# A four-stage block on one core: one written-out order, weights split in place, spare banks for the second group, the ramp on TensorE, and float32 attention products

## The chip, the cores and the metric

One Trainium2 chip, one core of it in use. Its engines are TensorE (PE; its weight loads are shown apart as PEld), VectorE (DVE), ScalarE (ACT), GpSimd (POOL) and SyncE (SP, which here issues every DMA). The metric is the device time of one execution in microseconds. The profiled execution has a span, from its first to its last instruction, and a time of its own, which is a little longer.

## The reference

`x` is 16 sequences of 128 tokens by 256 features, `ctx` a context of the same shape. Four residual stages follow one another; each takes a layer norm (LN) of the running `x`.

```
x = x + tanh(g_xattn[0]) * wkv(w, u, layernorm(x), ctx)              # a scan over time with two states
x = x + tanh(g_ffn[0])   * relu(ln(x) @ sign(up).T * up_scale) @ sign(down).T * down_scale * output_scale
q, k_new, v_new = ln(x) @ wq.T, ln(x) @ wk.T, ln(x) @ wv.T            # attention over [ctx, new], 128 + 128 keys here
x = x + tanh(g_xattn[1]) * (softmax(q @ [ctx, k_new].T / 16) @ [ctx, v_new]) @ wo.T
x = x + tanh(g_ffn[1])   * (shared_expert(ln(x)) + sum over the 3 best of 7 experts of p_e * expert_e(ln(x)))
expert(x) = (silu(x @ W1) * (x @ Wg)) @ W2                            # 256 x 256 each
```

The reference's key cache and value cache are both `ctx`. All data are float32.

## The kernel before

The 16 sequences are taken in eight groups of two (512 token-feature columns in a tile of 128 partitions). For one group the stages are: **wkv** (layer norm 0, transpose `ktr`, two exponentials, two scans, reciprocal, transpose back `ytr`, giving `x1`), **FFN** (layer norm 1, transpose `ltr1`, four pairs of up and down products with a relu between), **attention** (layer norm 2, `ltr2`, q, k, v, `score`, softmax, transpose of the probabilities `ptr`, `pv`, transpose `otr`, `wo`, giving `x3`) and **experts** (layer norm 3, `ltr3`, router logits, then for each of eight experts `h1`, `h2` and `out`).

TensorE multiplies in the reduced type float32r. To keep float32 precision each product is made of three: every operand is split into a high part (a rounding copy, on ACT) and a low part (a subtraction, on POOL or DVE), and hi·hi, lo·hi and hi·lo are accumulated. A 256 by 256 product over a group is so 12 matmuls of 128 rows by 256 columns. `weights_by_tokens` and `tokens_by_weights` issue such twelves, and `accumulate` (line 406 in the profile) every matmul but the transposes.

The engines are synchronised by semaphores alone. The order on each is set by tables of slots, `AT` in the main passages and `START_AT` in the first two. A passage of 25 slots works at three groups at once: experts of group g, attention and FFN of group g+1, wkv of group g+2. Passages 1 to 5 are one loop (`Fori`) in the program. The names that matter below are `at["..."]` for a slot, and `s["..."]` for a semaphore.

At the start, 36 pieces of weights of 256 KB come through a ring of seven buffers (`RING`, `load_piece`): eight are turned into signs on DVE (`sign_piece`), 28 are split on ACT and POOL (`split_piece`, lines 633 and 852), and a piece's DMA waits until the piece seven before it has been split. Layer norm ends with four small POOL instructions (`add_eps`, `rstd`, lines 782 to 790). The wkv stage adds a ramp in time, `-t * max(w, 0)`, to the normalised x on POOL (line 814) before `ktr`.

All PSUM work of the stages ahead of the experts goes through three banks, `side0` to `side2`, whichever group it is for, except that the first group's FFN uses the experts' banks. The experts' five others are `h1_0`, `h1_1`, `h2_0`, `h2_1` and `expert_out`. The wait that stands ahead of the single bank `expert_out` in each `out` product is

```python
                        pe.wait_ge(s["acc_done"], NE * g + d)
```

## Time and profile before

| | |
|---|---|
| median of 3 runs | 518.97 us (518.77 to 519.84) |
| the profiled execution: its own time | 519.55 us |
| its span | 517.7 us, 10208 instructions |
| PE busy, weight loads busy | 453.4 us (88%), 441.8 us (85%) |
| DVE, ACT, POOL busy | 358.9 us, 242.3 us, 262.4 us |
| DMA | 20.53 MB, 39 GB/s over the span |

The span's slices are 12.9 us each. A matmul's own duration in the profile includes its passage through the array, so the pace of a row of matmuls is read from the distance of their starts. The line numbers are those of the kernel before.

### The profile page before, as it was taken

To read this page: it belongs to the slowest core of one execution; us is meant where nothing else is said; L and a number is where in the kernel's file an instruction comes from. 1 tells how busy PE (TensorE), PEld (TensorE's weight loads), DVE (VectorE), ACT (ScalarE), POOL (GpSimd) and SP (SyncE) were. 2 spreads that over 40 slices of the span, in tenths; PEclk is the share of its full clock that TensorE was granted. 3 is DMA by queue.
4 is the path that set the end of the run, shared out by engine and by line. 5 is a ranking of instruction groups with operands and counts; after the bars stand their busy time and mean duration, and the time that the engine had idled before them with its cause. 6 is when DMAs were issued, how large, how long until landed. Compare 5 with 4: busy or idle time off the path is not lost.

```text
span 517.7 us, 10208 instructions
## 1 busy us (share of the span) xinstructions
PE 453.4 (88%) x3680; PEld 441.8 (85%) x3680; DVE 358.9 (69%) x790; ACT 242.3 (47%) x496; POOL 262.4 (51%) x321
## 2 busy tenths in 40 slices
PE   0056463999999999999999999999999999999996
PEld 0045352999999999999999999999999999999896
DVE  4773662499748977697769965997489765666654
ACT  2247554634464445734563456344654445343231
POOL 2469797555455624582457435553456234513132
PEclk9997696799999999999999999999999999999999
DMA  5435254001100110011000200011001000000000
GB/s 162 144 102 163 82 170 134 1 1 43 42 21 1 42 42 22 0 41 41 0 20 14 63 5 20 0 41 41 20 0 41 0 21 2 1 2 19 2 1 20
DMA packets 26760, 20.53 MB, mean 40 GB/s; under 512 B 2928, under 2 KB 26736, under 8 KB 26736
## 3 DMA queue, kind: packets, MB, share of 16 engines
q1 hardware_dynamic: 26736, 20.21, 13.3%
q8 instruction: 14, 0.23, 0.2%
q14 instruction: 10, 0.08, 0.0%
HBM read 18.11 MB, written 2.10 MB: 39 GB/s over the span
## 4 chain that ended last, share of the span: by engine, by line
PE 49%; POOL 21%; issue 19%; DVE 5%; ACT 3%; DMA 1%; SPq 1%; POOLq 0%; DVEq 0%; ACTq 0%
PE h L406 20%; PE side L406 15%; PE expert_out L406 11%; POOL gated_lo L798 5%; POOL moe_lo L852 4%; PE side L397 3%; POOL hid_lo L803 2%; POOL p_state L814 2%; POOL rstd_f L788 2%; POOL kl L841 1%; ACT xfn L638 1%; POOL rstd_f L790 1%; DMA gates_raw<-in_output_scale 1%; POOL rstd_w L788 1%; DVE q_state L1033 1%
## 5 line engine op out<-in xcount | busy, mean ns | idle before, releaser
L798 POOL TENSOR_TENSOR gated_lo<-work,gated_hi 128x512 fp32r<-128x512 f32 x64 | 82.8, 1294 | 97.6 <-ACT gated_hi L623 97.6
L406 PE MATMUL h<-xmh,moe_hi 128*128 128x256 f32 x512 | 84.7, 288 | 2.7 <-ACT cmp L627 2.0
L406 PE MATMUL h<-xmh,moe_lo 128*128 128x256 f32 x512 | 82.1, 282 | 0.0
L406 PE MATMUL h<-xml,moe_hi 128*128 128x256 f32 x512 | 82.0, 282 | 0.0
L406 PEld LDWEIGHTS h<-xmh,moe_hi 128*128 128x128 f32 x512 | 70.2, 191 | 4.4 <-issue 4.2
L406 PEld LDWEIGHTS h<-xml,moe_hi 128*128 128x128 f32 x512 | 70.3, 191 | 0.0
L406 PEld LDWEIGHTS h<-xmh,moe_lo 128*128 128x128 f32 x512 | 70.2, 190 | 0.0
L803 POOL TENSOR_TENSOR hid_lo<-hid,hid_hi 128x512 fp32r<-128x512 f32 x32 | 41.5, 1297 | 55.5 <-ACT hid_hi L633 55.3
L992 DVE SCALAR_TENSOR_TENSOR work<-expert_out,wgt,work 128x256 f32<-128x256 f32 x112 | 48.9, 478 | 15.6 <-PE expert_out L406 13.8
L997 DVE SCALAR_TENSOR_TENSOR work<-work,h 128x512 f32<-128x512 f32 x64 | 43.4, 678 | 14.0 <-ACT work L617 14.0
L617 ACT ACTIVATE work<-h 128x512 f32<-128x512 f32 x64 | 38.0, 594 | 31.4 <-PE h L406 31.3
L623 ACT ACTIVATE gated_hi<-work 128x512 fp32r<-128x512 f32 x64 | 40.0, 626 | 24.8 <-DVE work L1002 24.7
L1002 DVE TENSOR_TENSOR work<-work,h 128x512 f32<-128x512 f32 x64 | 44.0, 687 | 7.8 <-PE h L406 1.2
L406 PE MATMUL expert_out<-moe_hi,gated_hi 128*128 128x256 f32 x256 | 43.4, 291 | 1.7 <-DVE work L992 1.7
L638 ACT ACTIVATE xfn<-x,rstd_f 128x256 f32<-128x256 f32 x32 | 17.5, 594 | 57.3 <-POOL rstd_f L790 57.3
L406 PE MATMUL expert_out<-moe_lo,gated_hi 128*128 128x256 f32 x256 | 41.0, 282 | 0.0
L406 PE MATMUL expert_out<-moe_hi,gated_lo 128*128 128x256 f32 x256 | 41.0, 282 | 0.0
L406 PEld LDWEIGHTS expert_out<-moe_hi,gated_hi 128*128 128x128 f32 x256 | 34.6, 189 | 2.1 <-issue 2.1
L406 PEld LDWEIGHTS expert_out<-moe_hi,gated_lo 128*128 128x128 f32 x256 | 35.1, 188 | 0.0
L406 PEld LDWEIGHTS expert_out<-moe_lo,gated_hi 128*128 128x128 f32 x256 | 35.0, 189 | 0.0
L652 ACT ACTIVATE hid<-side,up_col 128x256 f32<-128x256 f32 x56 | 23.6, 477 | 14.7 <-PE side L406 14.7
L1033 DVE RECIPROCAL q_state<-q_state 128x128 f32<-128x128 f32 x32 | 29.0, 928 | 0.0
(191 smaller groups left out, 917.0 us busy)
## 6 DMA issues: line engine op xcount, KB each, us to landing
xw<-in_x SPq DMA_DIRECT2D x8, 256.0 KB, 2.9
vT<-in_ctxT_in SPq DMA_DIRECT2D x16, 128.0 KB, 2.4
ctxT_a<-in_ctxT_in SPq DMA_DIRECT2D x16, 128.0 KB, 2.4
ctx_a<-in_ctx_in SPq DMA_DIRECT2D x8, 256.0 KB, 3.0
more_raw<-in_W SPq DMA_DIRECT2D x8, 256.0 KB, 2.9
out<-work SPq DMA_DIRECT2D x8, 256.0 KB, 2.2
work<-in_W SPq DMA_DIRECT2D x6, 256.0 KB, 3.1
more_raw<-in_Wg SPq DMA_DIRECT2D x4, 256.0 KB, 2.8
```

Source lines behind the costliest of these rows:

```text
L406: last = nc.tensor.matmul(dst, a, b, start=(part == 0 and i == 0), stop=(part == parts - 1 and i == len(steps) - 1), skip_group_check=True)
L617: nc.scalar.activation(act_buf[:, e % 2], bank_h1[e % 2][:], ACT.Tanh, scale=0.5).then_inc(s["tanh_done"], 1)
L623: nc.scalar.activation(flat(gated_hi[:, e % 2]), act_buf[:, e % 2], ACT.Copy).then_inc(s["ghi_ready"], 1)
L638: last = nc.scalar.activation(dst[:, b], src[:, b], ACT.Identity, scale=rv[:, 1, b:b + 1], bias=rv[:, 2, b:b + 1])
L652: last = nc.scalar.activation(hid[:, p % 2, k * N:(k + 1) * N], hidden_bank(f, p)[:, k * N:(k + 1) * N], ACT.Relu, scale=up_col[:, 2 * p + ...
L798: nc.gpsimd.tensor_tensor(flat(gated_lo[:, e % 2]), act_buf[:, e % 2], flat(f32(gated_hi[:, e % 2])), ALU.subtract).then_inc(s["glo_ready" ...
L803: nc.gpsimd.tensor_tensor(flat(hid_lo[:, p % 2]), hid[:, p % 2], flat(f32(hid_hi[:, p % 2])), ALU.subtract).then_inc(s["hid_lo_ready"], 1)
L852: nc.gpsimd.tensor_tensor(lo, ring[n % RING], f32(hi), ALU.subtract).then_inc(s["split_lo_done"], 1)
L992: last = nc.vector.scalar_tensor_tensor(acc[:, b], bank_out[:, b * D:(b + 1) * D], wgt[:, b, e:e + 1], (x23 if e == 0 else acc)[:, b], ALU ...
L997: nc.vector.scalar_tensor_tensor(act_buf[:, e % 2], act_buf[:, e % 2], 1.0, bank_h1[e % 2][:], ALU.add, ALU.mult).then_inc(s["act_done"], 1)
L1002: nc.vector.tensor_tensor(act_buf[:, e % 2], act_buf[:, e % 2], bank_h2[e % 2][:], ALU.mult).then_inc(s["gated_ready"], 1)
L1033: nc.vector.reciprocal(part, part).then_inc(s["den_inv"], 1)
```

## The change

What it does:

- **Order.** The slot tables, the passages and the loop are gone. One table `AT` gives every operation of every group a place (a tick, 0 to 1551), and each engine's program is written out over the ticks. Nothing is looped any more: TensorE's listing grows from 502 rows to 930, POOL's from 181 to 210.
- **Weights.** Each raw piece is loaded into the memory of its own low part and split there (`sb_raw`). The ring is gone, and no DMA of a weight waits for anything. Signs are taken by ACT in one instruction for each piece instead of two on DVE.
- **Banks.** For group 1, `ktr`, `ytr`, `ltr1`, up and down use the experts' banks, and its FFN is placed ahead of the first expert.
- **Ramp.** POOL's addition is gone; four matmuls of two rows by 128 columns add it to the transposed x in PSUM.
- **Attention.** `score`, `pv` and `wo` are one float32 product each where they were three float32r ones: 12 matmuls become 4 of 256 columns, 8 of 128 columns and 4 of 256 columns. `pv` is computed transposed, so `otr` is gone, and the division by the row sum moves behind `wo`. The splits of q, k, v, the context, the probabilities and the attention's output are gone: ACT keeps one copy for each of q, k, v, the probabilities and the output.
- **Router.** Logits come out with tokens on partitions: 12 matmuls of 8 columns in place of 6 of 256 columns and 2 transposes. Some small instructions are merged; the shared expert comes first and not last.
- **Others.** The product `ea * v` moves from DVE to POOL; the low parts of the first group's hidden layer are made by DVE; x, x1 and x23 have two buffers each; `act_buf` shares memory with `gated_lo`, so `tanh` of an expert waits for the `out` two before.

```diff
-HI_AT = (13, 13, 17, 22, 23, 25, 25, 29, 29, 29, 29, 29, 30, 32, 33, 34, 34, 40, 40, 40, 43, 44, 44, 44, 44, 44, 45, 48)
-LO_AT = (12, 15, 18, 22, 23, 25, 28, 31, 32, 32, 36, 36, 37, 37, 37, 37, 39, 39, 39, 39, 40, 44, 45, 45, 46, 47, 47, 48)
...
+    "moe_lo": (102, 108, 113, 119, 123, 128, 133, 139, 144, 149, 154, 158, 162, 167, 191, 199, 207, 216, 221, 226,
+        228, 234, 236, 240),
...
+def due(op, tick):
+
+    return [n for n, at in enumerate(AT[op]) if at == tick]
...
+        def sb_raw(name, shape):
+
+            with nc.sbuf_tensor(name + "_raw", shape, F32) as raw:
+                pass
+            return sb(name, shape, F32R), raw
...
+        second = 1
+
+        def ktr_bank(g):
+            return bank_h2[0] if g == second else side[0]
...
+        def up_bank(f, p):
+            return bank_h1[p % 2] if f <= second else side[2]
...
-            def load_piece(n):
-
-                if n >= RING:
-                    if n - RING < SIGNS:
-                        sp.wait_ge(s["sign_done"], n - RING + 1)
-                    else:
-                        sp.wait_ge(s["split_lo_done"], n - RING - SIGNS + 1)
-                sp.dma_start(ring[n % RING], pieces[n]).then_inc(landed[n % RING], 16)
...
+                for n in due("ld_moe", tick):
+                    e, i = divmod(n, 3)
+                    sp.dma_start(moe_raw[:, e, i], rows_of(experts[e][i])).then_inc(s[f"ld_moe{e}"], 16)
...
+                    for c in range(C):
+                        for b in range(G):
+                            part = ktr_bank(g)[:, (c * G + b) * P:(c * G + b + 1) * P]
+                            nc.tensor.transpose(part, xwn[:, b, c * P:(c + 1) * P], ident[:])
+                            last = nc.tensor.matmul(part, w_row[:, c * P:(c + 1) * P], t_row[:], start=False, stop=True,
+                                                    skip_group_check=True)
...
-                    for i, (query, keys) in enumerate(((qh, kh), (ql, kh), (qh, kl))):
...
+                    accumulate([(side[2][:, b * 2 * T:(b + 1) * 2 * T], query(f)[:, c, b * P:(b + 1) * P], keys[:, :, c, b])
+                                for b in range(G) for c in range(C)], 0, 1).then_inc(s["score"], 1)
...
+                    accumulate([(side[0][:, c * N + b * P:c * N + (b + 1) * P], values[:, part, b, c * P:(c + 1) * P],
+                                 prob_t(f)[:, part, b]) for c in range(C) for b in range(G) for part in range(2)], 0, 1
+                               ).then_inc(s["pv_done"], 1)
...
+                    accumulate(tokens_by_weights(side[1], att_t(f), wo), 0, 1).then_inc(s["wo_done"], 1)
...
+                for n in due("sign_up", tick):
+                    act.wait_ge(s[f"ld_up{n}"], 16)
+                    nc.scalar.activation(up_sign[:, :, n * D:(n + 1) * D], up_raw[:, :, n * D:(n + 1) * D],
+                                         ACT.Sign).then_inc(s["up_signed"], 1)
...
+                for n in due("moe_lo", tick):
+                    e, i = divmod(n, 3)
+                    pool.wait_ge(s["moe_hi_done"], n + 1)
+                    nc.gpsimd.tensor_tensor(moe_lo[:, e, i], moe_raw[:, e, i], f32(moe_hi[:, e, i]),
+                                            ALU.subtract).then_inc(s["moe_lo_done"], 1)
```

**Order on POOL at the start.** POOL's queue before, from the middle of the start: `rstd_f` with `mv_f` is the layer norm 2 of group 0, `rstd` with `mv` the layer norm 1 of group 1, `moe_lo` the low part of an expert's weight, `eb` and `p_state` the wkv of group 1.

```order
L852 TENSOR_TENSOR moe_lo<-more_raw,moe_hi 128x512
L782 TENSOR_TENSOR rstd_f<-mv_f,eps 128x2
L783 TENSOR_TENSOR rstd_f<-mv_f,minus_one 128x2
L788 TENSOR_TENSOR rstd_f<-rstd_f,minus_half 128x2
L790 TENSOR_TENSOR rstd_f<-rstd_f 128x2
L852 TENSOR_TENSOR moe_lo<-work,moe_hi 128x512 x2
L852 TENSOR_TENSOR moe_lo<-more_raw,moe_hi 128x512
L818 TENSOR_TENSOR eb<-eb,vT 128x512
L845 TENSOR_TENSOR vl<-ctx_a,vh 128x512
L822 TENSOR_TENSOR p_state<-p_state,eb 128x512
```

The same stretch of POOL's queue in the changed kernel, from the end of layer norm 1 of group 0 to the end of layer norm 2 of group 0 (the second `rstd`) and beyond (`ea` is the product moved from DVE).

```order
L789 TENSOR_TENSOR rstd<-mv,rstd 128x4
L828 TENSOR_TENSOR moe_lo<-moe_lo_raw,moe_hi 128x512 x14
L781 TENSOR_TENSOR rstd<-mv,eps 128x2
L833 TENSOR_TENSOR ea<-ea,vT 128x512
L785 TENSOR_TENSOR rstd<-rstd,minus_half 128x2
L837 TENSOR_TENSOR eb<-eb,vT 128x512
L789 TENSOR_TENSOR rstd<-mv,rstd 128x4
L841 TENSOR_TENSOR p_state<-p_state,eb 128x512
L828 TENSOR_TENSOR moe_lo<-moe_lo_raw,moe_hi 128x512
```

Before, only the first three of the experts' low parts stand ahead of layer norm 2 of group 0; now fourteen of the 24 do, and two large products stand between its three small instructions.

**Order on TensorE at the start.** TensorE's queue before, around the first expert: `side0<-ident,xfn` is `ltr3` of group 0, `side2<-xh,up_sign` the first up product of group 1, `h1_0` and `h2_0` are the first expert.

```order
L406 MATMUL side1<-att_hi,hid_lo 128x256 x4
L397 MATMUL side2<-ident,ea 128x128 x4
L406 MATMUL side2<-xh,up_sign 128x256 x4
L406 MATMUL side2<-xl,up_sign 128x256 x4
L397 MATMUL side0<-ident,xfn 128x128 x4
L406 MATMUL h1_0<-xmh,moe_hi 128x256 x4
```

The same place in the changed kernel: `side1<-wo` is the output product of group 0's attention, `up_sign` and `down_sign` rows are group 1's FFN, `side0<-ident,xn2` is `ltr3` of group 0.

```order
L455 MATMUL side1<-wo,gated_lo_raw 128x256 x4
L455 MATMUL h1_1<-xh,up_sign 128x256 x4
L455 MATMUL h1_1<-xl,up_sign 128x256 x4
L455 MATMUL h1_0<-xh,up_sign 128x256 x4
L455 MATMUL h1_0<-xl,up_sign 128x256 x4
L455 MATMUL h2_0<-down_sign,hid_hi 128x256 x4
L455 MATMUL h2_0<-down_sign,hid_lo 128x256 x4
L455 MATMUL h1_1<-xh,up_sign 128x256 x4
L455 MATMUL h1_1<-xl,up_sign 128x256 x4
L455 MATMUL h2_0<-down_sign,hid_hi 128x256 x4
L455 MATMUL h2_0<-down_sign,hid_lo 128x256 x4
L449 MATMUL side0<-ident,xn2 128x128 x4
```

All of group 1's up products and three of its four down products now stand ahead of the first expert; before it was one up product.

**Order on TensorE in a main passage.** Attention before, with experts' products between: v, then `score` in three parts, one expert's `h1`, `ytr`.

```order
L406 MATMUL side0<-att_hi,xl 128x256 x4
L406 MATMUL side2<-kh,hid_hi 128x256 x4
L406 MATMUL side2<-kh,hid_lo 128x256 x4
L406 MATMUL side2<-kl,hid_hi 128x256 x4
L406 MATMUL h1_1<-xmh,moe_hi 128x256 x4
L406 MATMUL h1_1<-xmh,moe_lo 128x256 x4
L406 MATMUL h1_1<-xml,moe_hi 128x256 x4
L502 MATMUL side1<-ident,ea 128x128 x4
```

The changed kernel: v, `score` in one, `ytr`, one expert's `h2` (and further on `side0<-xl_raw,values 128x128 x8` for `pv` and `side1<-wo,hid_hi_raw 128x256 x4`, with an expert's product between them).

```order
L455 MATMUL side0<-att_hi,xl 128x256 x4
L455 MATMUL side2<-keys,hid_hi_raw 128x256 x4
L486 MATMUL side1<-ident,ea 128x128 x4
L455 MATMUL h2_0<-xmh,moe_hi 128x256 x4
L455 MATMUL h2_0<-xmh,moe_lo 128x256 x4
L455 MATMUL h2_0<-xml,moe_hi 128x256 x4
```

The count of matmuls falls; their type is float32, and independent products still stand between the steps of the chain.

## Rows read from the trace of the kernel before

**Rows 1.** The page: busy time, span in 40 slices (tenths), an instruction queue.

```profile
PE 453.4 (88%) x3680; PEld 441.8 (85%) x3680; DVE 358.9 (69%) x790; ACT 242.3 (47%) x496; POOL 262.4 (51%) x321
...
PE   0056463999999999999999999999999999999996
...
POOL 2469797555455624582457435553456234513132
...
q8 instruction: 14, 0.23, 0.2%
```

**Rows 2.** Stretches: length, busy of PE, PEld, DVE, ACT, POOL, clock, DMA, GB/s.

```profile
0.00:90.40 90.40, 34.81 (x184) 28.80 (x184) 49.23 (x97) 40.12 (x81) 61.52 (x86) 0.86 0.47 137
...
140.00:200.00 60.00, 59.59 (x503) 58.89 (x502) 45.97 (x105) 30.65 (x63) 30.62 (x39) 1.00 0.08 23
...
320.00:380.00 60.00, 59.58 (x503) 58.73 (x502) 45.96 (x107) 31.08 (x67) 30.71 (x36) 1.00 0.07 22
...
480.00:517.70 37.70, 32.27 (x266) 31.75 (x266) 20.82 (x48) 9.10 (x17) 10.34 (x8) 1.00 0.02 8
```

**Rows 3.** The chain in the loop, first and last repeat: start, length, what.

```profile
172.82 1.42 PE h L406 x12
...
393.30 1.43 PE h L406 x12
```

**Rows 4.** Order of time on PE in the loop: start, time, what.

```profile
301.32 0.63 PE L406 MATMUL h<-xmh,moe_hi 128*128 128x256 f32 x4
301.79 0.63 PE L406 MATMUL h<-xmh,moe_lo 128*128 128x256 f32 x4
...
311.17 0.60 PE L397 MATMUL side<-ident,xfn 128*128 128x128 f32 x4
311.53 0.60 PE L406 MATMUL expert_out<-moe_hi,gated_hi 128*128 128x256 f32 x3
...
320.33 0.29 PE L459 MATMUL expert_out<-ident,cmp 8*128 8x8 f32 x2
320.55 0.62 PE L406 MATMUL h<-xmh,moe_hi 128*128 128x256 f32 x3
```

**Rows 5.** A group on PE: shapes, count, busy, mean ns, idle before.

```profile
L459 PE MATMUL expert_out<-ident,cmp 8*128 8x8 f32 x16 | 2.3, 213 | 0.0
```

**Rows 6.** The chain over the start, in order of time.

```profile
6.19 5.46 DMA gates_raw<-in_output_scale
...
12.94 1.86 POOL p_state L814 x2
14.93 1.10 PE side L397 x4
...
30.62 0.48 POOL rstd L790
...
52.86 0.21 POOL rstd_f L790
...
78.06 4.89 POOL moe_lo L852 x4
...
86.78 2.04 PE side L406 x8
...
90.45 5.46 PE h L406 x24
```

**Rows 7.** Groups of instructions on POOL: busy, mean ns, idle before.

```profile
L852 POOL TENSOR_TENSOR moe_lo<-more_raw,moe_hi 128x512 fp32r<-128x512 f32 x14 | 18.7, 1346 | 2.9 <-ACT moe_hi L633 2.9
...
L818 POOL TENSOR_TENSOR eb<-eb,vT 128x512 f32<-128x512 f32 x8 | 16.6, 2071 | 6.8 <-DVE q_state L1019 6.8
```

**Rows 8.** Order of time at the end: start, time, what, idle before.

```profile
511.48 0.88 DVE L992 SCALAR_TENSOR_TENSOR work<-expert_out,wgt,work 128x256 f32<-128x256 f32 x2 [0.75 <-PE expert_out L406]
...
512.50 0.72 PE L406 MATMUL expert_out<-moe_hi,gated_hi 128*128 128x256 f32 x4 [1.06 <-DVE work L992]
...
515.12 0.37 SPq L342 DMA_DIRECT2D out<-work  x1
```

More of the change, by code:

```diff
@@ new lines, in hidden, with hidden_free, relu_through @@
+        def hidden(n):
+            i = n % 2
+            if n in (2, 3):
+                return gated_hi[:, i], gated_lo[:, i], act_buf[:, i]
+            return hid_hi[:, i], hid_lo[:, i], hid[:, i]
+        def hidden_free(n):
+            return max(n - 3, 0) if n < 6 else n - 1
+        own_relu = [n for n in range(NG * PAIRS) if n not in (1, 3)]
+        other_relu = [1, 3]
+        def relu_through(eng, n):
+            wait(eng, "relu_done", sum(k <= n for k in own_relu))
+            wait(eng, "relu_b_done", sum(k <= n for k in other_relu))
@@ new lines, in _ @@
+                for n in due("dn", tick):
+                    f, p = divmod(n, PAIRS)
+                    if f == 0:
+                        pe.wait_ge(s["dn_signed"], p + 1)
+                    if p == 0 and f > second:
+                        pe.wait_ge(s["x3_ready"], f)
+                    for i, (part, ready) in enumerate(zip(hidden(n), ("hid_hi_done", "hid_lo_done"))):
+                        pe.wait_ge(s[ready], n + 1)
+                        last = accumulate([(dn_bank(f)[:, b * D:(b + 1) * D], part[:, k * N + b * P:k * N + (b + 1) * P],
+                                            down_sign[:, 2 * p + k]) for k in range(2) for b in range(G)],
+                                          2 * p + i, 2 * PAIRS)
+                    last.then_inc(s["dn_done"], 1)
@@ L720, in layer_slot @@
-                if slot == at["exp_p_done"]:
-                    act.wait_ge(s["negmax_ready"], f + 1)
+                    wait(act, "pv_done", f)
+                    copy(flat(values[:, 1]), side[0][:], "vc", scale=-1.0)
+                for f in due("expp", tick):
+                    act.wait_ge(s["maxed"], f + 1)
+                    wait(act, "rowinv", f)
                     for b in range(G):
@@ L771, in _ @@
-            with act.Fori(1, NG - 2) as g:
-                passage(g, True, True, True)
-            passage(NG - 2, True, True, False)
-            passage(NG - 1, True, False, False)
+                                                    bias=row_max[:, b:b + 1], accum_out=row_sum[:, b:b + 1])
+                    last.then_inc(s["expp"], 1)
+                for f in due("pt_copy", tick):
+                    act.wait_ge(s["ptr"], f + 1)
+                    act.wait_ge(s["v_done"], f + 1)
+                    copy(flat3(prob_t(f)), side[1][:], "pt_copied")
@@ new lines, in _ @@
+                for f in due("r_exp", tick):
+                    act.wait_ge(s["r_step"], router_step(f, "r_max"))
+                    wait(act, "r_step", router_step(f - 1, "weighted"))
+                    for b in range(G):
+                        last = nc.scalar.activation(expo[:, b], logit[:, b], ACT.Exp, bias=red[:, 0, b:b + 1],
+                                                    accum_out=red[:, 1, b:b + 1])
+                    last.then_inc(s["r_exp"], 1)
+                for n in due("tanh", tick):
+                    act.wait_ge(s["h1_done"], n + 1)
+                    wait(act, "out_done", n - 1)
+                    nc.scalar.activation(act_buf[:, n % 2], bank_h1[n % 2][:], ACT.Tanh, scale=-0.5).then_inc(s["tanhed"], 1)
@@ L885, in _ @@
[L885 to L894 removed]
+            last.then_inc(s["consts"], 1)
```

1587 lines of the change are left out of this document (746 added, 841 removed), and 52 rows, old and new, of the table AT.

## The prediction

> **What bounds the kernel now.** I read the page first. TensorE is busy for 88% of the span, at nine tenths or more in every slice but the last from the eighth on, and far below that in the seven slices ahead of it [rows 1]. So there are two regimes, and they are priced apart.
>
> In the loop TensorE is the bound: in a stretch of 60 us it is busy for 59.6, while DVE is at 46, ACT and POOL at 31 [rows 2]. Its pace is read from starts. Four matmuls of 256 columns begin every 0.47 us, 0.1175 each; four float32 transposes take 0.36, and the three matmuls behind them last 0.60 where three take 0.63 - 0.1175 = 0.51, so 0.11 each; the two 8-wide transposes of the logits take 0.22 [rows 4]. The same place of the loop comes back after (393.30 - 172.82) / 4 = 55.1 us [rows 3]. A group is 460 matmuls by the code: 430 x 0.1175 + 28 x 0.11 + 0.22 = 53.8 us of pure work. Each repeat waits 1.3 us. Nothing that relieves DVE, ACT or POOL can give more than that here.
>
> At the start, to 90.4 us, TensorE has issued 184 matmuls, 156 of them of 256 columns [rows 2]: 18.3 + 3.1 = 21.4 us of work. The first expert begins at 90.45 [rows 6]. In the chain there, POOL's subtractions for weights stand ahead of what the path needs (4.9 us of `moe_lo` end at 82.95, just ahead of layer norm 3), and the up product of group 1 (86.78) stands ahead of `ltr3` [rows 6]. POOL is busy for 61.5 of 90.4 us [rows 2].
>
> The span is so 90.45 + (8 x 53.8 - 21.4 = 409.0) + waits, and 517.7 leaves 18.2 us of waits: 2.6 at the first expert, whose 24 matmuls take 5.46 us where full pace takes 2.8 [rows 6]; 7.8 in six repeats; from the last product's wait for the bank (1.06) [rows 8] and what follows its end (about 3.5) 4.6; and 3.2 elsewhere.
>
> **The change in the main passages.** 388 matmuls of a group (experts, FFN, q, k, v) stay, 45.6 us. The rest was 42 x 0.1175 + 28 x 0.11 + 0.22 = 8.2 us. It becomes 24 transposes (2.64), four ramp matmuls, 12 logits of 8 columns, and 16 float32 products. The ramp matmuls and the logits load 128 weight columns and stream few: nearest is the 8-wide transpose at 0.11, ends 0.08 and 0.1175; I take 0.11, 1.8 us for the sixteen. If such short float32r products were made in four passes it would be up to 0.47 each, 16 x 0.36 = 5.8 us more for a group.
>
> A float32 product that is no transpose does not occur in the trace. Below, the nearest row is the float32r matmul of the same shape, 0.1175. Above, the kernel itself makes float32 of three float32r products and leaves out lo·lo; a full one has four parts, 4 x 0.1175 = 0.47. I take 0.45 for 256 columns, near the upper end, since hardware that keeps the full precision has to make these parts. For 128 columns the ends are 0.11 and 4 x 0.11 = 0.44. Four passes of half the columns would be 0.235. How much the weight loads add is what I am least sure of: two 8-wide matmuls last 0.29 us together [rows 4] and one 0.213 on the mean [rows 5], so the second began 0.08 after the first and a load of 128 columns needs no more than that. A load for each of four passes gives 0.32, a load for each half of the weights stays hidden; I take 0.27.
>
> The Trainium skill, in FP8 and Floating Point Precision under TensorE Precision Notes, says that true FP32 takes four passes through the array; no row here shows it. By that price, with 0.1175 a pass, the eight products of 256 columns cost 3.76 us a group.
>
> So the rest is 8 x 0.45 + 8 x 0.27 + 1.8 + 2.64 = 10.2 us, against 8.2: **+1.9 us a group, +15.4 us in all**, a group at 55.8. With the ends of the float32 prices it is 6.2 to 11.7, that is -16 to +28 us over eight groups. All of it is on the path, since TensorE is full there.
>
> Against it stands what waits less. The attention loses its low parts on DVE and its `otr`, which are under other groups' products anyway, so I cost that at nothing; the cover is TensorE's queue, with one expert product (1.4 us) or more between the steps, and without it about 2 us of each chain would show. `ea * v` goes to POOL (a like product takes 2.07 [rows 7]); POOL at half load hides it. `tanh` now waits for the `out` two experts before; an expert is 36 matmuls, 4.2 us, so that `out` is long over. The loop's turn disappears. I leave 1.1 of the 1.3 us of waiting a repeat, 6.6 for 7.8. Written-out code has to be fetched: the fetches are 0.23 MB on a queue at 0.2% [rows 1], and the DMA share is 0.08 [rows 2], so nothing.
>
> **The change at the start.** `norm0` stood behind ACT's wait for the gates, landed at 11.65; now it stands ahead, and POOL's ramp addition (1.86) is gone, so `ktr` can begin near 9 instead of 14.93 [rows 6]. But the exponentials now stand behind the gates' `tanh` and two signs of 0.6 each: about 12 instead of 16. Behind, `ea * v` on POOL in a row (2.07 for 0.68) gives some back. The scale of layer norm 1 of group 0, ready at 31.1 [rows 6], I put at 28.
>
> Then POOL is the path: 14 `moe_lo` x 1.346 = 18.8 [rows 7], then layer norm 2 with `ea` and `eb` products between, 0.2 + 2.07 + 0.7 + 2.07 + 0.2 = 5.2: ready at 52.0, against 53.07 [rows 6]. The FFN of group 0 is faster (up products 3 us earlier, low parts on DVE), but its cover is POOL's queue, and the gain is lost there. What it is late for is only layer norm 2.
>
> From there to the first expert it was 90.45 - 53.07 = 37.4 us. Gone, as I read the steps of that stretch: 3.5 of the `moe_lo` wait (POOL reaches the last low part at about 52 + 10 x 1.346 + 4 = 69), 3.2 behind group 1's up product, 2.3 of `otr` and its copies, about 3.4 of low parts, queued weight splits on ACT and the third part of `score`. Added: 16 float32 products for 36, 5.8 - 4.2 = 1.6. This leaves 26.6: **first expert at 78.5**, ends 73 and 87. By then TensorE has done 156 x 0.1175 + 52 x 0.11 + 5.8 = 29.8 us of work, 8.4 more, since group 1's FFN lies ahead. The weights' 36 pieces no longer wait; at the 137 GB/s with a share of 0.47 of the start [rows 2] the engines can move 290, so 10.5 MB are in by about 40 us, ahead of POOL.
>
> **Sum.** 78.5 + (8 x 55.8 - 29.8 = 416.6) + waits. Of the waits 2.6 at the first expert become 1.3 (TensorE is busy just ahead of it), the repeats 6.6, the end stays 4.6, elsewhere 1.6: 14.1. Span 509.2; the profiled execution's own time was 1.85 above its span and the median 0.6 below that: **510 us**.
>
> **The rivals.**
> - *Weight loads bound the float32 products* (the other side). If each pass waits for a load as slow as a transpose's step, `pv` costs 0.44 a product and the others 0.47: (0.17 + 0.02) x 8 x 8 = 12 us more, **522**, slower than before. For it: float32 transposes of 128 columns take 0.11 and not half of 0.1175 [rows 4]. Against: the 0.08 above. It decides from 1.1 us a group over my sum, `pv` at 0.41.
> - The Trainium skill, TensorE: Matmul & The Clock Gate, LDWEIGHTS, gives a load of P columns P / 1.2 ns, 107 ns for 128. It would bind every 128-column pass and make this rival true; the 0.08 above speaks against it.
> - *The start doesn't shrink.* POOL has about 34 us of splits, which no edit shortens; if its order delays layer norms 2 and 3 as before, the first expert begins at 90 and the time is 510 + 11 = **521**. For it: the fourteen splits ahead of layer norm 2. Against: POOL has no split left behind 69 us.
> - *Float32 products are cheap*, two passes: 0.235 and 0.11 give -3.0 us a group, **486**. Against: it would be the precise product for less than the kernel pays for three parts.
> - *Short float32r products are dear*: somewhere in the 5.8 us a group above; half of it gives **533**.
>
> **How the numbers follow.** Forecast 0.52 (its own range 501 to 518); weight loads 0.20; start unmoved 0.09; cheap 0.06; short products dear 0.04; and a start shorter than forecast, first expert at 70 or before, 0.09 (about 501). A median of this kernel tells about 0.2%, 1 us, from no change. Faster: most of the forecast (0.50), cheap, short start, and a fifth of the second and third: 0.70. Slower: 0.25. Same: 0.05. Range: with 486 and 533 left out, **498 to 523**.
>
> **What the profile would show.** The first `h1` near 78; a repeat of the passage at 56.9 us (below 55 for cheap float32, 58.5 for the weight loads); starts of `score`'s products 0.45 apart and of `pv`'s 0.27; POOL without a gap from 28 to 52 and layer norm 2 behind it; the last `moe_lo` near 69, no matmul of an expert waiting for it. I am wrong if TensorE shows gaps in the main passages beyond 1.5 us a group, or if the order lets a chain run dry of cover.

## The result and the profile after

The changed kernel takes **517.19 us** (median of 20 runs, 514.87 to 519.17), the kernel before 519.77 in the same session (20 runs, 518.4 to 520.6). The ratio is 0.9944, 95% interval 0.9931 to 0.9957. So the change gives 0.56%, 2.6 us, where 9 us (1.7%) were forecast: the sign holds and the time lies in the range, but less than a third of the gain is there. The profiled execution took 515.61 us, 1.6 below the median, with a span of 513.7.

The page of the changed kernel, with the rows that answer to [rows 1]:

```profile
PE 467.0 (91%) x3680; PEld 452.3 (88%) x3680; DVE 315.3 (61%) x698; ACT 235.8 (46%) x484; POOL 229.7 (45%) x264
...
PE   2063689999999999999999999999999999999996
...
POOL 2799975423453344514553254514551352222331
...
q8 instruction: 30, 0.49, 0.4%
```

TensorE is now the busier by 13.6 us and everything else has less to do. Stretches, with the columns of [rows 2]:

```profile
0.00:83.80 83.80, 41.62 (x240) 35.11 (x240) 45.62 (x96) 47.06 (x95) 60.37 (x86) 0.92 0.50 150
140.00:200.00 60.00, 60.00 (x486) 58.68 (x485) 39.36 (x88) 27.82 (x60) 25.47 (x28) 1.00 0.07 23
```

In the main passages TensorE has no idle time at all, against 0.41 of 60 us before, and DVE falls from 46.0 to 39.4 [rows 2]. Where the time goes instead is seen in the order of time on PE, in the passage that comes back every repeat:

```profile
289.62 1.95 PE L455 MATMUL side<-xl_raw,values 128*128 128x128 f32 x16
...
292.84 1.89 PE L455 MATMUL side<-wo,hid_hi_raw 128*128 128x256 f32 x8
...
308.29 0.27 PE L476 MATMUL side<-ident,p_state 128*128 128x128 f32 x1
308.49 0.32 PE L477 MATMUL side<-t_row,w_row 2*128 2x128 f32 x1
308.74 0.33 PE L476 MATMUL side<-ident,p_state 128*128 128x128 f32 x1
...
310.02 0.32 PE L477 MATMUL side<-t_row,w_row 2*128 2x128 f32 x1
310.27 0.74 PE L455 MATMUL side<-down_sign,hid_hi 128*128 128x256 f32 x4
...
315.17 0.65 PE L455 MATMUL h<-xmh,moe_hi 128*128 128x256 f32 x4
315.65 0.64 PE L455 MATMUL h<-xmh,moe_lo 128*128 128x256 f32 x4
316.12 0.65 PE L455 MATMUL h<-xml,moe_hi 128*128 128x256 f32 x4
...
318.05 0.50 PE L455 MATMUL expert_out<-gate_hi,xmh 128*128 128x8 f32 x4
318.41 0.59 PE L455 MATMUL expert_out<-gate_lo,xmh 128*128 128x8 f32 x4
318.86 0.59 PE L455 MATMUL expert_out<-gate_hi,xml 128*128 128x8 f32 x4
```

Each float32 product is two records: `wo`'s four are eight records, 0.2155 us apart in the trace, so 0.43 for a product; the eight of `pv` are sixteen records some 0.112 apart, 0.22 for one. Four logits take 0.45, 0.11 each. But `ktr`, four transposes and four ramp matmuls in turn, lasts from 308.29 to 310.27: 1.98 us for eight instructions, 0.25 each, where [rows 4] had 0.36 for four transposes. The ramp matmuls are the only ones here with two rows (`2*128`); all others have 128. And four products of an expert begin every 0.48 us, not every 0.47. The same place comes back at 251.10, 308.29 and 365.48: a repeat of 57.19 us. Every repeat below is that of this steady part.

The start, in the order of time on PE:

```profile
54.41 1.11 PE L449 MATMUL side<-ident,xn 128*128 128x128 f32 x4 [10.86 <-ACT xn L639]
57.57 1.11 PE L486 MATMUL h<-ident,ea 128*128 128x128 f32 x4 [2.05 <-DVE ea L961]
58.34 1.20 PE L455 MATMUL side<-gated_hi,att_hi 128*128 128x256 f32 x4
...
64.19 1.89 PE L455 MATMUL side<-keys,gated_hi_raw 128*128 128x256 f32 x8
66.05 0.66 PE L449 MATMUL expert_out<-ident,ea 128*128 128x128 f32 x4
...
81.83 0.30 PE L476 MATMUL side<-ident,p_state 128*128 128x128 f32 x1 [0.56 <-DVE xml L871]
...
83.84 0.74 PE L455 MATMUL h<-xmh,moe_hi 128*128 128x256 f32 x4
```

The first expert begins at 83.84, 6.6 us earlier than before and 5.3 later than forecast. Three things stand out: the transposes of y of group 1 stand ahead of q and wait 2.05 us for DVE; `ktr` of group 2 stands ahead of the first `h1` and takes 2.0; and POOL's path, below, is slower than it was.

```profile
27.89 10.37 POOL L828 TENSOR_TENSOR moe_lo<-moe_lo_raw,moe_hi 128x512 fp32r<-128x512 f32 x8
39.18 1.29 POOL L828 TENSOR_TENSOR moe_lo<-moe_lo_raw,moe_hi 128x512 fp32r<-128x512 f32 x1 [0.92 <-ACT moe_hi L634]
40.92 8.47 POOL L828 TENSOR_TENSOR moe_lo<-moe_lo_raw,moe_hi 128x512 fp32r<-128x512 f32 x5 [0.45 <-ACT moe_hi L634]
...
49.51 1.25 POOL L833 TENSOR_TENSOR ea<-ea,vT 128x512 f32<-128x512 f32 x1
...
53.04 0.19 POOL L789 TENSOR_TENSOR rstd<-mv,rstd 128x4 f32<-128x4 f32 x1
```

### The profile page after: what moved, and what is told of

Same layout as the page of the kernel before. It is cut to its first block, busy times and chain, and to the rows that moved or that the text cites. A ratio compares the mean times of both kernels' runs of the same rounds, so it can differ in the third digit from the quotient of the medians.

```text
span 513.7 us, 9898 instructions
## 1 busy us (share of the span) xinstructions
PE 467.0 (91%) x3680; PEld 452.3 (88%) x3680; DVE 315.3 (61%) x698; ACT 235.8 (46%) x484; POOL 229.7 (45%) x264
## 4 chain that ended last, share of the span: by engine, by line
PE 88%; DVE 3%; POOL 2%; ACT 2%; issue 2%; DMA 1%; SPq 1%; DVEq 0%; ACTq 0%
PE h L455 38%; PE side L455 24%; PE expert_out L455 20%; PE side L449 2%; POOL moe_lo L828 1%; PE side L477 1%; DMA gates_raw<-in_output_scale 1%; PE side L476 1%; PE side L486 1%; PE side L568 1%; DVE q_state L950 1%; DVE ea L958 1%; DVE ea L961 0%; DVE x L1092 0%; DVE down_row L919 0%
## 5 line engine op out<-in xcount | busy, mean ns | idle before, releaser
L849 POOL TENSOR_TENSOR gated_lo<-gated_lo_raw,gated_hi 128x512 fp32r<-128x512 f32 x64 | 87.8, 1372 | 130.2 <-ACT gated_hi L634 129.5
L634 ACT ACTIVATE gated_hi<-gated_lo_raw 128x512 fp32r<-128x512 f32 x66 | 41.6, 631 | 71.0 <-DVE gated_lo_raw L1077 65.9
L1072 DVE SCALAR_TENSOR_TENSOR gated_lo_raw<-gated_lo_raw,h 128x512 f32<-128x512 f32 x64 | 43.4, 678 | 40.7 <-ACT gated_lo_raw L770 40.5
L1092 DVE SCALAR_TENSOR_TENSOR x<-expert_out,wgt,x 128x256 f32<-128x256 f32 x112 | 48.7, 476 | 31.6 <-PE expert_out L455 30.7
L770 ACT ACTIVATE gated_lo_raw<-h 128x512 f32<-128x512 f32 x64 | 38.0, 594 | 62.9 <-PE h L455 42.6
L1077 DVE TENSOR_TENSOR gated_lo_raw<-gated_lo_raw,h 128x512 f32<-128x512 f32 x64 | 43.6, 681 | 22.4 <-PE h L455 21.8
L846 POOL TENSOR_TENSOR hid_lo<-hid_lo_raw,hid_hi 128x512 fp32r<-128x512 f32 x28 | 37.9, 1355 | 42.4 <-ACT hid_hi L634 42.3
L781 POOL TENSOR_TENSOR rstd<-mv,eps 128x2 f32<-128x2 f32 x24 | 4.6, 190 | 78.4 <-DVE mv L867 78.4
L828 POOL TENSOR_TENSOR moe_lo<-moe_lo_raw,moe_hi 128x512 fp32r<-128x512 f32 x24 | 32.7, 1388 | 1.4 <-ACT moe_hi L634 1.4
```

Source lines behind the costliest of these rows:

```text
L634: nc.scalar.activation(dst, src, ACT.Copy, scale=scale).then_inc(s[done], 1)
L770: nc.scalar.activation(act_buf[:, n % 2], bank_h1[n % 2][:], ACT.Tanh, scale=-0.5).then_inc(s["tanhed"], 1)
L828: nc.gpsimd.tensor_tensor(moe_lo[:, e, i], moe_raw[:, e, i], f32(moe_hi[:, e, i]), ALU.subtract).then_inc(s["moe_lo_done"], 1)
L846: nc.gpsimd.tensor_tensor(lo, raw, f32(hi), ALU.subtract).then_inc(s["hid_lo_done"], 1)
L849: nc.gpsimd.tensor_tensor(gated_lo[:, n % 2], act_buf[:, n % 2], f32(gated_hi[:, n % 2]), ALU.subtract).then_inc(s["glo_done"], 1)
L1072: nc.vector.scalar_tensor_tensor(act_buf[:, n % 2], act_buf[:, n % 2], 1.0, bank_h1[n % 2][:], ALU.add, ALU.mult).then_inc(s["act_done"], 1)
```

## Experiments

### The ramp matmuls

**Ramp on POOL.** `ktr` is four transposes again; POOL adds `ramp` to `p_state` before them. Two new tiles, `ramp` and `time_col`, stand ahead of most others and shift them in memory.

```
-                            nc.tensor.transpose(part, xwn[:, b, c * P:(c + 1) * P], ident[:])
-                            last = nc.tensor.matmul(part, w_row[...], t_row[:], start=False, ...)
+                            last = nc.tensor.transpose(part, xwn[:, b, c * P:(c + 1) * P], ident[:])
...
+                    for b in range(G):
+                        last = nc.gpsimd.tensor_tensor(xwn[:, b], xwn[:, b], ramp[:], ALU.add)
```

> The changed kernel with the ramp added on POOL before the transposes, as the kernel before did; ktr is four transposes again. In the changed kernel ktr is four pairs of transpose and ramp matmul that begin 0.25 us apart, 2.04 us a group. If that passage costs what its starts show, ktr falls to 0.44 us, a repeat from 57.19 to 55.6 us, and eight groups give 12.8 us; POOL's 1.9 us for the first group hides behind the gates' tanh at 11.4 us. Time 517 to about 505. Rival: the 2.04 us are only how starts are spread (the matmuls behind it catch up, or the wait for the low part of the layer norm lay in it); then the repeat falls by no more than four matmuls of 0.11, 0.45 us a group, and the time by 3 to 4 us, to 513.

Measured: 502.02 us, ratio to the kernel before 0.9647 (0.9626 to 0.9669). The repeat is 54.61, 2.6 us shorter, one more than the ramp pairs' own 1.6:

```profile
301.09 0.60 PE L478 MATMUL side<-ident,p_state 128*128 128x128 f32 x4
301.44 0.70 PE L459 MATMUL side<-down_sign,hid_hi 128*128 128x256 f32 x4
301.98 0.62 PE L459 MATMUL side<-down_sign,hid_lo 128*128 128x256 f32 x4
```

The theory holds, the rival falls. But the matmuls around it had become faster too (0.46 for four), which I had not expected of it.

**The same number of instructions in another order.** Four transposes first, then the four ramp matmuls.

```
                             nc.tensor.transpose(part, xwn[:, b, c * P:(c + 1) * P], ident[:])
+                    for c in range(C):
+                        for b in range(G):
+                            part = ktr_bank(g)[...]
                             last = nc.tensor.matmul(part, w_row[...], t_row[:], start=False, ...)
```

> The changed kernel with the four transposes of ktr first and the four ramp matmuls behind them, instead of in turn; the number of instructions and of columns is the same. The ramp's sum may replace the transposed x instead of being added to it, so that part of the computation is not kept. Theory (going back and forth between a float32 transpose and a float32r matmul is what costs): transposes begin 0.11 apart, ramp matmuls 0.11 to 0.12 apart, ktr takes about 1.0 us instead of 2.04 and a repeat 56.2 instead of 57.2, time 517 to about 509. Rival (a float32r matmul with two rows of weights and 128 columns is dear by itself, 0.40 us): the transposes take 0.44 and the ramp matmuls 1.6 us, ktr and the repeat stay as they are.

One run: 509.96 us, repeat 56.30. In this order the output is wrong, as if part of the sum in `ktr` were lost; which part it is stays open. So the kernel serves for the time of its instructions alone.

```profile
248.12 0.60 PE L476 MATMUL side<-ident,p_state 128*128 128x128 f32 x4
248.65 0.66 PE L480 MATMUL side<-t_row,w_row 2*128 2x128 f32 x4
249.23 0.74 PE L455 MATMUL side<-down_sign,hid_hi 128*128 128x256 f32 x4
249.81 0.64 PE L455 MATMUL side<-down_sign,hid_lo 128*128 128x256 f32 x4
```

`ktr` lasts 1.11 us instead of 1.98. So the ramp matmul isn't dear by itself (0.58 for four, 0.11 from one to the next in their midst); what costs is each change between a transpose and a ramp matmul. Seven such changes cost 0.87 us more than one.

The theory put this down to the change of type, float32 to float32r. The trace of the changed kernel speaks against it. Here four float32 transposes stand between float32r products, all of 128 rows:

```profile
287.75 0.60 PE L568 MATMUL side<-ident,xn 128*128 128x128 f32 x4
288.10 0.72 PE L455 MATMUL expert_out<-moe_hi,gated_hi 128*128 128x256 f32 x4
288.66 0.64 PE L455 MATMUL expert_out<-moe_lo,gated_hi 128*128 128x256 f32 x4
```

The eight instructions from 287.75 to 288.66 take 0.91 us, and 4 x 0.109 + 4 x 0.12 at their own pace is 0.92: a change of type alone costs nothing that shows. The grouped kernel has the opposite case, from a ramp matmul to a product of `down_sign`, both float32r and of 2 and 128 rows. The last ramp matmul and the first `down_sign` product take 0.42 us together where 0.11 + 0.12 would be their pace, so 0.19 more; from the last transpose over the first ramp matmul it is 0.37 for 0.22, 0.15 more. What the dear steps share is a change in the number of rows. The weight loads show what happens there: within a row of products of 128 rows a load starts about 0.12 us ahead of its matmul, but in `ktr`, behind the first transpose, it starts together with it:

```profile
308.49 0.18 PEld L477 LDWEIGHTS side<-t_row,w_row 2*128 2x128 f32 x1 [0.17 <-issue]
308.74 0.14 PEld L476 LDWEIGHTS side<-ident,p_state 128*128 128x128 f32 x1
309.00 0.18 PEld L477 LDWEIGHTS side<-t_row,w_row 2*128 2x128 f32 x1
```

No run changed the number of rows and nothing else, so this reading rests on the steps in the traces, and why the load comes late stays open.

### The pace of all other matmuls

**Loops of the kernel before written out.** All its loops over groups become plain ones.

```
-            with pe.Fori(1, NG - 2) as g:
+            for g in range(1, NG - 2):
```

> The kernel before with its loops over groups written out, nothing else. In the changed kernel, which is written out, the experts' matmuls begin 0.1196 us apart on the mean, in the kernel before 0.1184; over some 390 matmuls of eight groups that is about 4 us. Theory (written-out code, fetched once, has a slightly slower pace): the mean pace in this kernel is 0.1195 as well and the time 3 to 4 us above the kernel before, about 523, less what the loop's turns cost (0.3 us each, 2 us in all). Rival (the pace comes from something else, such as what DVE and ACT do beside it): pace 0.1184, time at or up to 2 us below the kernel before's 519.8.

Measured: 519.23 us, ratio 0.9994 (0.9981 to 1.0006); the mean step between products of one expert is 118.8 ns, as in the kernel before within 0.1. The theory of written-out code falls, and the loop's turns were not worth anything measurable either.

**32 unused bytes.** No instruction is changed.

```
         minus_row = sb("minus_row", [2, 1])
+        unused = sb("unused", [P, 8])
```

> The changed kernel with one unused tile of 32 bytes a partition declared behind minus_row, so that every tile declared later starts 32 bytes further on: xmh, xml and gated_hi, which began at multiples of 64 bytes, begin 32 off, and xh, xl and hid_hi the other way about, as they do in the kernel before and in the one with the ramp on POOL. No instruction is changed. In the changed kernel the experts' matmuls begin 0.119 us apart on the mean, in the kernel before 0.118, with the ramp on POOL 0.117. Theory (where the tiles lie sets that): pace 0.117, a repeat 56.3 instead of 57.19 us, time 517 to about 511. Rival (the ramp matmuls on PE, or their instructions, slow those around them): pace 0.119, repeat 57.2, time unchanged.

Measured: 511.22 us, ratio 0.9826 (0.9807 to 0.9844), repeat 56.29. 32 bytes a partition of nothing gave more than twice what the whole change gave.

**Ramp on POOL, its tiles declared last,** is the counter-check: the other tiles lie where the changed kernel has them.

> The ramp added on POOL, as before, but its two tiles declared last, so that all other tiles lie where they do in the changed kernel. Theory (addresses set the pace): pace 0.119, repeat 57.19 - 1.6 = 55.6 us instead of the 54.61 of the kernel with these tiles in the middle, time about 508. Rival (the ramp matmuls on PE slow those around them): pace 0.117, repeat 54.6, time 502.

Measured: 507.03 us, repeat 55.53. So of the 15.2 us of the first experiment 10.2 are the ramp's (1.66 a repeat) and 5.0 the placement's.

The other placements, in the order in which they ran (a pad in the kernel before, one ahead of `xmh` alone, 64 bytes, both groups of tiles at 64, both at 0, and all at 64 with the ramp on POOL):

> The kernel before with its loops written out (519.2 us, repeat 55.1, pace 0.118) and 32 unused bytes a partition behind time_col, so that its tiles lie as in the changed kernel: xmh, xml and gated_hi at multiples of 64 bytes, xh, xl and hid_hi 32 off. Theory (the placement, not the edits, cost the changed kernel 0.9 us a repeat): a repeat 56.0 us, time about 526. Rival (the kernel before doesn't mind, since its tiles have other places among each other): 519.

> The changed kernel with the unused 32 bytes declared just ahead of xmh, so that only xmh, xml, gated_hi and gated_lo and the small tiles behind them move (to 32 off a multiple of 64); x, xh, xl, the hidden and the scan's tiles stay as they are. If the experts' own operands set the pace: pace 0.117, repeat 56.5 (390 of the matmuls x 0.002), 512 us. If the tiles of FFN, attention and the other engines' work set it: repeat 57.1, 517.

> The changed kernel with 64 unused bytes a partition behind minus_row: xmh, xml, gated_hi and gated_lo begin 64 bytes off a multiple of 128 (before 0), xh, xl and the hidden tiles 96 off (before 32). Theory (the offset from a multiple of 128 sets the pace: 64 fast, 32 in between, 0 and 96 slow): h products 0.1145 apart instead of 0.1195, FFN and attention 0.118 to 0.119 instead of 0.117; repeat 57.19 - 288 x 0.004 + 0.1 = 56.1. Rival (only the offset from a multiple of 64 counts): all as in the changed kernel, repeat 57.19.

> The changed kernel with two pads of 32 bytes, behind minus_row and ahead of xmh, so that both groups of operands begin 64 off a multiple of 128. Theory: experts' pace 0.1145 to 0.116, FFN and attention 0.113 to 0.116, repeat 57.19 - 1.9 = 55.3, time about 504. Rival (only multiples of 64 count): xmh's group as in the changed kernel and xh's as with one pad, repeat 56.8, time 514.

> The changed kernel with 96 bytes behind minus_row and 32 ahead of xmh: both groups of operands begin at multiples of 128. Theory: experts 0.1195, FFN and attention 0.119 to 0.120, repeat 57.4, time 518. Rival (any move of the tiles helps, and the changed kernel's place is the odd one): repeat below 56.5.

> The ramp on POOL (502.0 us, repeat 54.61, xh's group at 64 and xmh's at 32 off) with 32 bytes ahead of xmh, so that all are at 64. Theory: repeat 54.61 - 0.8 = 53.8, time 496. Rival: no change from 502.

All of them in one table. Offsets are those of the start of a tile from a multiple of 128 bytes in a partition, worked out from the order and the sizes in which the tiles are declared, each rounded up to 32 bytes; the step is the mean time between the starts of neighbouring products of one tile of the experts from 90 to 500 us.

| kernel | xmh, gated | xh, hidden | step, ns | repeat, us | time, us |
|---|---|---|---|---|---|
| changed | 0 | 32 | 119.8 | 57.19 | 517.2 |
| 32 bytes | 32 | 64 | 117.6 | 56.29 | 511.2 |
| 32 ahead of `xmh` | 32 | 32 | 117.7 | 56.69 | 512.7 |
| 64 bytes | 64 | 96 | 116.2 | 56.13 | 508.3 |
| all at 64 | 64 | 64 | 116.4 | 56.18 | 509.4 |
| all at 0 | 0 | 0 | 118.6 | 57.01 | 514.6 |
| ramp on POOL | 32 | 64 | 117.4 | 54.61 | 502.0 |
| the same, tiles last | 0 | 32 | 119.8 | 55.53 | 507.0 |
| the same, all at 64 | 64 | 64 | 116.3 | 54.44 | 502.2 |
| before, written out | 32 | 64 | 118.8 | 55.1 | 519.2 |
| the same, 32 bytes | 64 | 96 | 115.4 | 54.70 | 516.1 |

Read down the step: with the experts' operands at 64 it is 115.4 to 116.4 in four kernels, at 32 117.4 to 118.8 in four, at 0 118.6 to 119.8 in three. The step repeats from kernel to kernel: four others whose tiles lie as in the changed one (grouped ramp, `wo` in float32r and the two with moves in the start) have 119.7 or 119.8. And moving `xmh` and `gated` alone (third row) did to it what moving all did. In four products the difference is just visible. 64 bytes:

```profile
312.76 0.63 PE L456 MATMUL h<-xmh,moe_hi 128*128 128x256 f32 x4
313.23 0.63 PE L456 MATMUL h<-xmh,moe_lo 128*128 128x256 f32 x4
313.70 0.63 PE L456 MATMUL h<-xml,moe_hi 128*128 128x256 f32 x4
```

My expectation for the kernel before was wrong in sign: it gained 0.8% with the same 32 bytes (ratio to the kernel before 0.9916, written out alone 0.9994), since they brought its `xmh` from 32 to 64 and not to 0. Multiples of 64 therefore don't explain the effect; the offset from 128 sorts the experts' steps of all eleven kernels, but for an overlap of 0.2 ns. It isn't the whole rule: all at 64 should have given 55.3 and gave 56.18, no better than with `xh` at 96; all at 0 gave 57.01 and not 57.4. With the ramp on POOL, all at 64 shortened the repeat by 0.17 and not 0.8, and the time (502.2) not at all: the rival of that run holds. What in the memory or the engine does it stays open.

### The float32 products

**`wo` in float32r,** without the low parts of both operands.

```
-            return halves(act_buf[:, 0] if f == 0 else hid_hi_raw[:, 1])
+            return halves(gated_lo[:, 0] if f == 0 else hid_hi[:, 1])
```

> The changed kernel with the four products of wo of each group in float32r instead of float32; the low parts of both operands are left out, so this part is computed less precisely. By the starts of these products (8 records 0.2155 us apart, so 0.431 for one) and 0.12 for a float32r product, each group's wo takes 0.48 instead of 1.72 us: repeat 57.19 - 1.25 = 55.95, time 517 to 508. Rival (the time is hidden or given back at the next wait, since wo stands in a chain that wakes other engines): repeat above 56.6.

One run: 506.08 us, repeat 56.10, that is 1.09 less where the starts promised 1.25. The price of a float32 product lies on the path nearly whole.

### The start

**Moves in the table of order,** each at one of the places named above (`move` gives one entry a new tick; the ticks are multiplied by ten to make room).

```
+AT = {k: tuple(10 * t for t in v) for k, v in AT.items()}
+move("var2", 0, 1661)
+move("rstd2", 0, 1662)
+move("shift2", 0, 1663)
+move("ytr", 1, 2101)
+move("x2l", 0, 1915)
+move("ktr", 2, 2745)
+move("hid_lo", 1, 2621)
```

> The changed kernel with six entries of the table of order moved, all in the start: POOL does the three small steps of layer norm 2 of group 0 ahead of the last low part of a weight and of the product ea*v of group 1; PE does the transposes of y of group 1 behind q, k and v of group 0, and DVE the low part of x2 ahead of y of group 1; ktr of group 2 stands behind the first h1; one low part of group 1's FFN behind the shift of layer norm 3. Theory (the start's chain is set by the order of the table, at three places): layer norm 2's scale ready at 49.6 us instead of 53.2, q begins at 53.5 instead of 58.3, first expert at 78 instead of 83.8 (one more us of it by ktr moved), time 517 to 511. Rival: a later wait takes it back (group 1's FFN, which is the cover under group 0's attention, becomes late, or the low parts of the expert weights): the first expert begins after 82 and the time is within 2 us of the changed kernel's.

Measured: 520.75 us, ratio 1.002 (1.0004 to 1.0036): 3.6 us slower than the changed kernel, which neither theory had. q began at 55.57 but waited in its middle:

```profile
59.14 1.22 PE L468 MATMUL side<-gated_lo,att_hi 128*128 128x256 f32 x4 [1.52 <-DVE gated_lo L884]
```

DVE had the low part of x2 behind a scan of group 1, which waited for POOL; then the transposes of y came late, and the softmax's maximum stood behind statistics that waited for a DMA. **The second attempt** put the low part ahead of that scan. These three entries differ from the first attempt; the others stay.

```
+move("moe_lo", 13, 1835)
+move("x2l", 0, 1785)
+move("ytr", 1, 2051)
```

> The changed kernel with eight entries of the table of order moved, second attempt at the start. In the first, DVE's low part of x2 stood behind the scan of the numerator of group 1 (54.51 to 56.78) and was ready at 59.1, so that q waited for it; here it stands ahead of that scan, the fourteenth low part on POOL stands behind the products of v, and the transposes of y of group 1 stand behind k. Theory (only these places keep the start long): low part of x2 ready near 54.7, the value product's inputs done near 60 instead of 63.5, score at 61 instead of 64.2, first expert at 80 instead of 83.8, time 517 to 513. Rival (the start is held by work and not by its order: what is moved back there is the next that the chain waits for): first expert at 83 or later, time 516 or more.

Measured: 516.34 us, ratio 0.9939 (0.992 to 0.9958), not to be told from the changed kernel. Order of time on PE:

```profile
52.45 1.19 PE L469 MATMUL side<-gated_hi,att_hi 128*128 128x256 f32 x4 [0.73 <-issue]
...
60.93 1.89 PE L469 MATMUL side<-keys,gated_hi_raw 128*128 128x256 f32 x8
65.22 1.11 PE L463 MATMUL expert_out<-ident,ea 128*128 128x128 f32 x4 [2.40 <-ACT ea L653]
...
67.92 3.79 PE L469 MATMUL side<-gated_lo_raw,values 128*128 128x128 f32 x16 [0.69 <-ACT gated_lo_raw L648]
...
81.35 0.70 PE L469 MATMUL h<-xmh,moe_hi 128*128 128x256 f32 x4
```

q begins 5.9 us earlier, `score` 3.3, and then it is gone: TensorE waits 2.40 us for layer norm 1 of group 1, which comes at 65.22 instead of 66.05, and `pv` then runs at a lower clock, 3.4 us where it took 1.8. The windows show it, first this kernel and then the changed one:

```profile
63.00:66.00 3.00, 0.79 (x4) 0.81 0.30 87
66.00:71.00 5.00, 4.31 (x20) 0.50 0.00 0
```

```profile
63.00:66.00 3.00, 3.00 (x20) 1.00 0.00 0
66.00:71.00 5.00, 3.10 (x24) 1.00 0.18 52
```

TensorE was busy for 0.79 of the 3 us ahead and was granted half its speed, the 1.2 GHz level, behind them; in the changed kernel it was busy throughout and kept full speed. The first `h1` and the `ktr` of group 2 are both done at 84.84 here and at 85.37 there: 0.5 us apart. The wait for y, the order of layer norm 2 and `ktr` ahead of `h1` were each real and none of them was worth its length: behind them stood the other group's chain. The same moves with the ramp on POOL, and eleven instead of eight, gave nothing either (502.23 and 502.47 us, first expert at 84.26 and 83.16):

> The ramp on POOL (502.0 us, first expert at 85.0) with the same eight moves. Theory: first expert at 81, time 498. Rival: the time stays at 501 to 503, since the moves give nothing.

> The ramp on POOL with eleven moves in the start: the eight of the attempt before, and DVE's statistics of x of group 3 (which waited for its DMA to 63.2 with the maximum of the softmax behind it) behind that maximum, one low part on POOL out of the steps of layer norm 1 of group 1, and norm0 of group 2 on ACT behind the softmax. Theory: maximum at 62.7 instead of 64.2, transposes of layer norm 1 of group 1 at 64.0 instead of 65.2, first expert 1.5 us earlier, time 500. Rival (the moves give nothing, as the eight did): 501 to 503.

**Ramp on PE for groups 0 and 1, on POOL behind them.**

```
+                    if g > second:
+                        pe.wait_ge(s["ramped"], g - second)
...
+                            if g <= second:
+                                last = nc.tensor.matmul(part, w_row[...], t_row[:], start=False, ...)
```

> The ramp on PE for groups 0 and 1, as in the changed kernel, and on POOL from group 2 on; tiles lie as in the kernel with the ramp on POOL (502.0 us, first expert 85.0, repeat 54.61). Theory (POOL's two additions at the start, 1.3 to 1.9 us each, push the chain of groups 0 and 1): the first expert begins at 83.84 - 1.6 = 82.2, repeat 54.6, time 499. Rival (the start doesn't depend on where the ramp is added): first expert 85, time 502.

The profiled execution does what the theory says, first expert at 82.10 and 499.42 us; the other five runs took 502.3 to 503.4, the median 502.48. In its trace POOL's two additions cost the start 2.9 us, but most runs don't keep that gain, and no profile shows why. The version to take is the plain one, ramp on POOL, 502.0 us: 3.5% below the kernel before and 2.9% below the changed one.

## Why the prediction came out too low

**The step that failed** is in the change in the main passages: "The ramp matmuls and the logits load 128 weight columns and stream few: nearest is the 8-wide transpose at 0.11, ends 0.08 and 0.1175; I take 0.11, 1.8 us for the sixteen." For the logits it held, 0.11. For `ktr` the sum had 4 x 0.11 + 4 x 0.11 = 0.88 us and measured 1.98: 1.1 a group, 9 us in all, as much as the whole gain forecast. I priced each instruction by the nearest of its kind and not the sequence; the ramp matmuls of two rows stand one by one between transposes of 128, and the grouped experiment shows that this alternation is what costs. The upper end of 0.1175 was no bound, since the row it came from held no such pair. The kernel before did hold a weaker case, its two transposes of eight rows [rows 4]: from the second of them over the first product behind it to the next takes 0.36 us, where their own pace is 0.20. The rival of dear short float32r products had a price of this size for a wrong reason: in a row ramp matmuls and logits alike begin 0.11 apart.

**The pace** was taken over unchanged, 45.6 us for the 388 matmuls that stay. The mean step was 118.8 ns before and 119.8 after, and the table shows that with the same instructions it can be 116.2 to 119.8 in the changed kernel, 115.4 to 118.8 in the kernel before. New tiles ahead of the old ones are part of a change; I gave them no thought. Against the kernel with 32 bytes more this costs the changed kernel 0.9 us a repeat, 6 us in all; against the kernel before it is some 0.4 a group. The 0.1175 was itself low: it was read from two rows, and the mean of the kernel before is 118.8. So "each repeat waits 1.3 us" was misread too. [rows 2] has TensorE idle for 0.41 of 60 us, 0.4 a repeat; the other 0.9 was pace and dear steps, which no relief of other engines could give back.

**The float32 products** were sized well and a little high: 0.43 for 0.45 and 0.22 for 0.27, 0.5 us a group to the good. The text held 0.235 for `pv`, four passes of half the columns, and passed it by. The rival of 522, a slow weight load for each pass, didn't come, since a product is two records and not four; but transposes, logits and `pv`'s records all stand 0.109 to 0.112 apart, so my argument that a load needs no more than 0.08 was weak. It rested on the one step between two matmuls of eight rows and eight columns, and I carried it over to 128 rows. The Trainium skill, FP8 and Floating Point Precision, TensorE Precision Notes, says that true FP32 takes four passes. An estimate by that, 4 x 0.1175 = 0.47, agrees with the 0.43 measured within a tenth. The Trainium skill, TensorE: Matmul & The Clock Gate, LDWEIGHTS, gives 107 ns for a load of 128 columns; the 0.109 to 0.112 agree with it, the 0.08 did not.

**The repeat** was forecast at 56.9 and is 57.19 in its steady part. That looks like a hit and is luck, a sum of errors: 1.2 for `ktr` with the step out of it, 0.8 for the pace (up to 0.0023 for each of the 388), less 0.5 for the float32 products, and less the 1.1 of waits that I left and that are 0, since TensorE's 60.00 of 60 us are all busy. The sign that I had named for being wrong, gaps of more than 1.5 us a group, could not show it: the cost lies in steps between matmuls, which the profile counts as busy.

**The start.** Layer norm 1 of group 0 was ready at 27.94, forecast 28. The fourteen low parts took 21.5 us, 1.54 each with gaps of 1.4, where 14 x 1.346 = 18.8 was the sum; `ea` and `eb` took 1.25 and 1.70, not 2.07, so layer norm 2 came at 53.2, forecast 52.0. TensorE's work to the first expert was 156 x 0.1175 + 28 x 0.11 + 24 x 0.25 + 16 float32 products of 5.2 together = 32.6 us, 2.8 over the sum, because three `ktr` lie in it. What remains of the 5.3 us, 2.5, is put down to waiting as a difference; not all of the 2.8 is on the path, since in the grouped kernel, whose three `ktr` are 2.6 shorter in all, the first expert begins at 82.62, 1.2 earlier. I had listed what was gone from the chain and subtracted its length (3.5, 3.2, 2.3, 3.4); the experiments with the order show that lengths on a chain don't add up to a gain where a second chain, layer norm 1 of group 1, runs close behind.

**Sum.** Span 509.2 forecast, 513.7 measured: `ktr` +9, float32 products -4, waiting at the start +2.5, waits and pace behind it -3 (what is left over). The rest of the distance to the median is that the profiled execution lies 1.6 below it here, while I took it to lie 0.6 above. The end is as forecast: 1.06 of waiting at the last product, the store issued at 511.20. The fetches of the written-out code, 0.49 MB on a queue at 0.4%, cost nothing that shows; the written-out kernel before agrees.

## What to carry to other kernels

Price a sequence, not an instruction: where a change sets two kinds of matmul in turn, above all of different numbers of rows, look for a row that has both, and if there is none, take the price as unknown, or keep the two kinds apart where the result allows it. A step worked out as removed from a chain is worth what lies between it and the next chain behind, so look for that chain before subtracting. And when a change of a few tenths of a per cent to one per cent is judged in a kernel that TensorE bounds, move its tiles by 32 and by 64 bytes first: here the placement alone was worth as much.

## What was not expected of the hardware

Transposes of 128 rows and matmuls of two rows in turn begin 0.25 us apart, against 0.11 for either in a row of its own; a change between float32 and float32r at 128 rows costs nothing that shows (0.91 us for eight where 0.92 is their pace). The pace of float32r matmuls of 256 columns follows where the operands begin in a partition: 115.4 to 119.8 ns a step over the offsets tried, 57.19 to 56.13 us a repeat with the same instructions, 517.2 to 508.3 us in all; the offset from a multiple of 128 bytes sorts it, not fully. And a float32 product is two records, 0.43 us at 256 columns and 0.22 at 128.
